# Encoder steps of ScalarE and VectorE moved later, operand sums in place, and sums taken from GpSimd to accumulating DMAs

**Profile.** How to read it: one execution, slowest core, us unless ns; L and a number is a source line. 1 busy time by engine, 2 the same in 40 slices (tenths; PEclk the granted TensorE clock), 3 DMA queues, 4 the chain that set the end, 5 groups by cost and what they waited for, 6 DMA issues and landing times. The chain is left out here.

```text
span 3265.4 us, 34435 instructions
## 1 busy us (share of the span) xinstructions
PE 2848.7 (87%) x12152; PEld 2300.8 (70%) x12152; DVE 1993.8 (61%) x2539; ACT 1093.3 (33%) x1563; POOL 928.9 (28%) x712
## 2 busy tenths in 40 slices
PE   6998889999998798979999995899979877767788
PEld 5876667778776576868888884777767656555666
DVE  2488756744587657642222124989956999999344
ACT  3333353224333443222211120433343334333354
POOL 2254334102443616000000000110116666666200
PEclk9999999999999899989999998999989889888899
DMA  8754438677743456654333337999942111122431
GB/s 237 175 155 141 115 96 197 205 227 184 180 151 112 114 140 144 217 171 193 137 146 138 157 136 188 206 222 205 234 150 75 39 39 45 39 71 98 152 108 45
DMA packets 200293, 472.20 MB, mean 145 GB/s; under 512 B 19762, under 2 KB 87346, under 8 KB 186100
## 3 DMA queue, kind: packets, MB, share of 16 engines
q1 hardware_dynamic: 177888, 371.86, 37.0%
q0 software_dynamic: 15088, 50.68, 9.1%
q10 hardware_dynamic: 7204, 48.24, 3.6%
HBM read 372.15 MB, written 98.57 MB: 144 GB/s over the span
## 5 line engine op out<-in xcount | busy, mean ns | idle before, releaser
L51 PE MATMUL enc_acc<-enc_b_hi,enc_w_hi 128*128 128x512 f32 x1792 | 723.4, 404 | 149.8 <-DVE enc_w_lo L559 140.3
L52 PE MATMUL enc_acc<-enc_b_lo,enc_w_hi 128*128 128x512 f32 x1792 | 711.6, 397 | 0.0
L53 PE MATMUL enc_acc<-enc_b_hi,enc_w_lo 128*128 128x512 f32 x1792 | 710.7, 397 | 0.0
L51 PEld LDWEIGHTS enc_acc<-enc_b_hi,enc_w_hi 128*128 128x128 f32 x1792 | 345.1, 193 | 255.2 <-issue 109.4
L559 DVE TENSOR_TENSOR enc_w_lo<-enc_w_raw,enc_w_hi 128x1024 fp32r<-128x1024 f32 x224 | 349.9, 1562 | 235.8 <-ACT enc_w_hi L444 235.6
L53 PEld LDWEIGHTS enc_acc<-enc_b_hi,enc_w_lo 128*128 128x128 f32 x1792 | 344.7, 192 | 74.5
L52 PEld LDWEIGHTS enc_acc<-enc_b_lo,enc_w_hi 128*128 128x128 f32 x1792 | 345.8, 193 | 71.2 <-issue 1.0
L444 ACT ACTIVATE enc_w_hi<-enc_w_raw 128x1024 fp32r<-128x1024 f32 x224 | 235.1, 1050 | 335.8 <-DVE enc_w_raw L554 161.4
L51 PE MATMUL sup_bank<-sup_w_hi,sup_a_hi 128*128 128x512 f32 x512 | 220.4, 430 | 111.0 <-POOL sup_a_lo L1346 90.0
L410 POOL DMA_DIRECT2D enc_w_raw<-in_w_enc x96 | 85.7, 898 | 647.7 <-DMA enc_w_raw<-in_w_enc 645.0
L820 DVE TENSOR_SCALAR proj_stage_d<-proj_acc,proj_b_col 128x512 f32<-128x512 f32 x64 | 43.6, 744 | 289.0 <-PE proj_acc L53 289.0
(11 more groups left out here) (189 smaller groups left out, 5329.8 us busy)
## 6 DMA issues: line engine op xcount, KB each, us to landing
enc_w_raw<-in_w_enc SPq DMA_DIRECT2D x288, 512.0 KB, 4.3
enc_w_raw<-in_w_enc POOLq DMA_DIRECT2D x96, 512.0 KB, 6.4
qkv<-proj_stage_d SPq DMA_DIRECT2D x32, 1024.0 KB, 3.9
attn_kk<-qkv SPq DMA_DIRECT2D x64, 512.0 KB, 16.6
qkv<-proj_stage_a ACTq DMA_DIRECT2D x24, 1024.0 KB, 3.9
proj_s_raw<-s SPq DMA_DIRECT2D x18, 1024.0 KB, 7.7
sup_a_raw<-attn SPq DMA_DIRECT2D x68, 256.0 KB, 3.3
s<-enc_block SPq DMA_DIRECT2D x64, 256.0 KB, 5.3
```

The lines of the kernel that those rows point to most:

```text
L51: nc.tensor.matmul(out, ah, bh, start=first, stop=False)
L52: nc.tensor.matmul(out, ah, bl, start=False, stop=False)
L53: return nc.tensor.matmul(out, al, bh, start=False, stop=last)
```

**Old kernel.**

| what | value |
|---|---|
| median of 3 runs | 3267.26 us (3265.35 to 3267.8) |
| time of the profiled execution, and its span | 3267.16 us, 3265.4 us |
| TensorE matmul, busy | 2848.7 us (87%) |
| VectorE, busy | 1993.8 us (61%) |
| ScalarE, busy | 1093.3 us (33%) |
| GpSimd, busy | 928.9 us (28%) |
| encoder matmuls, high by high (L51), low by high in b (L52), in w (L53) | 1792 of each |
| encoder matmuls' last stretch | 185 of them in 1400 to 1500 us, none after |

**Computes.**

```python
def enc(W1, b1, g, be, W2, b2):
    h = gelu(_ln(x @ W1.T + b1, g, be), approximate=False)
    return (h @ W2.T + b2).reshape(Bsz, N, D)          # x: 1024 x 2048, W1 and W2: 2048 x 2048, float32
sr = enc(er_W1, er_b1, er_g1, er_be1, er_W2, er_b2)
si = enc(ei_W1, ei_b1, ei_g1, ei_be1, ei_W2, ei_b2)
...
```

**Modification.** The steps of ScalarE and VectorE are laid out anew: evictions of the first four banks go from steps 5 to 7 to steps 6 to 8, those of the second four from steps 9 to 11 to steps 10 to 13, and the activation operands are prepared at step 7 and steps 0 to 2 instead of 5 to 7 and 0. Sums of activation quadrants are made in place. Twelve of the twenty for each g are accumulating DMAs within the chip's SBUF, issued by GpSimd, and eight, the subtractions, stay GpSimd `tensor_tensor`. All sums for the statistics become accumulating DMAs, two for each of seven steps, after ScalarE has copied the first tile. The first product's weights are loaded in two parts and added by VectorE. The raw weights have five slots in place of four, and stores are issued five steps behind in place of three.

```diff
-        SLOTS, RAWS, WS, LEAD = 4, 4, 3, 3
+        SLOTS, RAWS, WS, LEAD, ADDS, LAG = 4, 5, 3, 3, 3, 5
...
-        b_tmp = m.sb("b_tmp", [P, 2, HALF])
...
         W_OF = [("A21", "A22", ALU.add), ("A22",), ("A11", "A12", ALU.add), ("A11", "A22", ALU.add),
                 ("A12", "A22", ALU.subtract), ("A21", "A11", ALU.subtract), ("A11",)]
...
-        B_OF = [("B11",), ("B21", "B11", ALU.subtract, None), ("B22",), ("B11", "B22", ALU.add, None),
-                ("B21", "B22", ALU.add, "B21"), ("B11", "B12", ALU.add, "B11"), ("B12", "B22", ALU.subtract, "B22")]
+        B_OF = [("B11", None), ("B21", ("B21", "B11")), ("B22", None), ("B22", "B11"),
+                ("B21", "B22"), ("B11", "B12"), ("B22", ("B11", "B22"))]
...
-        EVICT_AT = {1: (0,), 2: (1, 2), 3: (3,)}
+        EVICT_AT = ({6: (0, 1), 7: (2,), 8: (3,)}, {10: (0,), 11: (1,), 12: (2,), 13: (3,)})
...
+            return 8 * g + (4 if p == M3 else 0) + kp + 1
+        def additions_b(g, p):
+            return 3 * g + 1 + (M1, M7, M6).index(p)
+        def added(g, p):
+            return W_OF[p][-1] == ALU.add and (g, p) != (0, 0)
+        def raws(g, p):
+            return 1 if added(g, p) or len(W_OF[p]) == 1 else 2
+        def upto(g, p, count):
...
-        STATS_AT = [{(0, M7, 2): (0, 1), (0, M7, 3): (2,), (0, M7, 4): (3,), (0, M6, 0): (4,), (0, M6, 1): (5,),
-                     (0, M6, 3): (6,), (0, M6, 4): (7,)},
-                    {(0, M3, 7): (0, 1), (1, M2, 0): (2, 3), (1, M2, 3): (4, 5), (1, M2, 4): (6, 7)}]
+        STATS_AT = [{(0, M7, 3): (0,), (0, M7, 4): (1,), (0, M7, 5): (2,), (0, M7, 7): (3,), (0, M6, 0): (4,), (0, M6, 1): (5,),
+                     (0, M6, 4): (6,), (0, M6, 6): (7,)},
+                    {(0, M3, 7): (0,), (1, M2, 0): (1,), (1, M2, 1): (2,), (1, M2, 2): (3,), (1, M2, 4): (4,), (1, M2, 5): (5,),
+                     (1, M2, 6): (6,), (1, M2, 7): (7,)}]
         STAT_MM = [(0, M6, 7), (1, M2, 7)]
-        ROOT_AT = [(0, M3, 0), (1, M4, 0)]
+        ROOT_AT = [(0, M3, 1), (1, M4, 1)]
         NORMS = [["C11"] * 4 + ["C21"] * 4, ["C22"] * 4 + ["C12"] * 4]
-        NORMS_AT = [{(0, M3, 1): 0, (0, M3, 2): 1, (0, M3, 3): 2, (0, M3, 4): 3,
-                     (1, M2, 1): 4, (1, M2, 2): 5, (1, M2, 3): 6, (1, M2, 4): 7},
-                    {(1, M4, 1): 0, (1, M4, 2): 1, (1, M4, 3): 2, (1, M4, 4): 3,
-                     (1, M5, 1): 4, (1, M5, 2): 5, (1, M5, 3): 6, (1, M5, 4): 7}]
+        NORMS_AT = [{(0, M3, 2): 0, (0, M3, 3): 1, (0, M3, 4): 2, (0, M3, 5): 3,
+                     (1, M2, 1): 4, (1, M2, 3): 5, (1, M2, 4): 6, (1, M2, 5): 7},
+                    {(1, M4, 2): 0, (1, M4, 3): 1, (1, M4, 4): 2, (1, M4, 5): 3,
+                     (1, M5, 2): 4, (1, M5, 3): 5, (1, M5, 4): 6, (1, M5, 5): 7}]
         def norm_order(half):
...
@@ -241,27 +240,23 @@
                 for p in range(PRODUCTS):
                     for i in range(ITEMS):
                         yield g, p, i
-            for i in range(4):
+            for i in range(6):
                 yield GEMMS, 0, i
         def evictions(g, p, i):
-            if i in EVICT_AT:
-                gg, pp = before(g, p)
-                if gg >= 0:
-                    return gg, pp, 1, EVICT_AT[i]
-            elif i - 4 in EVICT_AT and g < GEMMS:
-                return g, p, 0, EVICT_AT[i - 4]
+            for fg in range(2):
+                for gg, pp, ii in ((g, p, i), (*before(g, p), i + ITEMS)):
+                    if 0 <= gg < GEMMS and ii in EVICT_AT[fg]:
+                        return gg, pp, fg, EVICT_AT[fg][ii]
             return None
         def preparing(g, p, i):
-            if i == 0 and (g, p) != (0, 0) and g < GEMMS:
-                return g, p, 3
-            if i >= 5:
-                gg, pp = after(g, p)
-                if gg < GEMMS:
-                    return gg, pp, i - 5
+            if i < 3 and (g, p) != (0, 0) and g < GEMMS:
+                return g, p, i + 1
+            if i == 7 and after(g, p)[0] < GEMMS:
+                return *after(g, p), 0
             return None
...
-                back = (g * 7 + p) * 8 + i - 3
+                if (g, p, i) == (1, M6, 0):
+                    sp.wait_ge(b_lo_done, pair(1, M7, 3) + 1)
+                    load_x(2, "B11")
+                if (g, p, i) == (1, M6, 7):
+                    for kp in range(4):
+                        sp.wait_ge(b_added[kp], 16 * additions_b(1, M6))
+                    load_x(2, "B22")
+                if (g, p, i) == (1, M3, 6):
+                    sp.wait_ge(b_sum, sums_b(1, M3, 3))
+                    load_x(2, "B21")
+                if (g, p, i) == (2, M2, 0):
+                    sp.wait_ge(b_lo_done, pair(1, M3, 3) + 1)
+                    load_x(2, "B12")
+                back = (g * 7 + p) * 8 + i - LAG
...
             def sum_b(g, p, kp):
-                x, y, op, place = B_OF[p]
-                ready(g, x, kp)
-                ready(g, y, kp)
-                if place is None:
-                    if kp or p == M1 or g:
-                        gg, pp, kk = (g, p, kp - 1) if kp else (g, M4, 3) if p == M1 else (g - 1, M1, 3)
-                        pool.wait_ge(b_lo_done, pair(gg, pp, kk) + 1)
-                    to = b_tmp[:]
+                name, how = B_OF[p]
+                if isinstance(how, str):
+                    if p == M1:
+                        pool.wait_ge(b_lo_done, pair(g, M5, kp) + 1)
+                        ready(g, how, kp)
+                    elif p == M7:
+                        pool.wait_ge(b_lo_done, pair(g, M4, kp) + 1)
+                    else:
+                        pool.wait_ge(b_sum, sums_b(g, M4, kp))
+                        ready(g, how, kp)
+                    if additions_b(g, p) > 1:
+                        pool.wait_ge(b_added[kp], 16 * (additions_b(g, p) - 1))
+                    nc.gpsimd.dma_start(two(g, name, kp), two(g, how, kp), accum_op=ALU.add).then_inc(b_added[kp], 16)
+                    return
+                if p == M4:
+                    ready(g, "B11", kp)
+                    ready(g, "B21", kp)
                 else:
-                    pool.wait_ge(b_lo_done, pair(g, M1, 0))
-                    pool.wait_ge(b_sum, sums_b(*{M7: (g, M1, 3), M6: (g, M7, 3), M3: (g, M6, 3)}[p]))
-                    to = two(g, place, kp)
-                nc.gpsimd.tensor_tensor(to, two(g, x, kp), two(g, y, kp), op).then_inc(b_sum, 1)
+                    pool.wait_ge(b_added[kp], 16 * additions_b(g, M6))
+                    pool.wait_ge(b_lo_done, pair(g, M1, kp) + 1)
...
                 n = norm_number(g, half)
                 if not j:
                     return
-                for which in range(2):
-                    at = 14 * n + 2 * (j - 1) + which
-                    if which:
-                        pool.wait_ge(sq_done, 8 * n + j + 1)
-                    else:
-                        final(g, half, j)
-                    if j == 1:
-                        if not which:
-                            final(g, half, 0)
-                            p = (M7, M3)[half]
-                            pool.wait_ge(b_lo_done, pair(g, p, 3) + 1)
-                        a, b = (sq[0], sq[1]) if which else (two(g, *STATS[half][0]), two(g, *STATS[half][1]))
-                    else:
-                        pool.wait_ge(acc_done, at - 1)
-                        a, b = (acc2, sq[j % 2]) if which else (acc, two(g, *STATS[half][j]))
-                    nc.gpsimd.tensor_tensor(acc2 if which else acc, a, b, ALU.add).then_inc(acc_done, 1)
+                if j == 1:
+                    pool.wait_ge(sq_done, 9 * n + 2)
+                else:
+                    pool.wait_ge(tile_added[0], 16 * (7 * n + j - 1))
...
-                if g < GEMMS and added(p):
+                if g < GEMMS and added(g, p):
                     r, k = raw_index(g, p, i), additions(g, p, i)
                     pool.wait_ge(raw_landed[r % RAWS], 16 * (r // RAWS + 1))
-                    if k >= 2:
-                        pool.wait_ge(raw_added[k % 2], 16 * (k // 2))
-                    nc.gpsimd.dma_start(in_slot(r), block_of(g, p, i, 1), accum_op=ALU.add).then_inc(raw_added[k % 2], 16)
+                    if k >= ADDS:
+                        pool.wait_ge(raw_added[k % ADDS], 16 * (k // ADDS))
...
                             stats(first, half, j)
                 gg, pp = after(g, p)
-                if gg < GEMMS and len(B_OF[pp]) > 1:
-                    if B_OF[pp][3] is None:
-                        if i >= 4:
-                            sum_b(gg, pp, i - 4)
-                    elif i < 4:
-                        sum_b(gg, pp, i)
+                if gg < GEMMS and B_OF[pp][1] and i >= 4:
+                    sum_b(gg, pp, i - 4)
...
                     act.wait_ge(b_sum, sums_b(g, p, kp))
-                    of = b_tmp[:] if B_OF[p][3] is None else two(g, B_OF[p][3], kp)
+                elif g % 2:
+                    act.wait_ge(gelu_done, gelu_of(g, name, kp))
```

(150 more changed lines are left out.)

**Forecast.** The prediction took the encoders as bound by TensorE, idle 140.3 us behind the weights' low parts. Recovering two thirds, 94 us, gave 3267 - 94 = 3173 us, range 3115 to 3245.

**Outcome.** New time over old: 0.9657, so faster.

| | before | after |
|---|---|---|
| median | 3267.53 us (4 runs) | 3156.07 us (4 runs, 3152.59 to 3158.57) |
| ratio, 95% interval | 1 | 0.9657, 0.9641 to 0.9674 |
| span of the profiled execution | 3265.4 us | 3153.7 us |
| first and last encoder matmul begin | 20.2 and 1441.4 us | 13.1 and 1327.6 us |

The kernel became 111 us faster. The first matmul of the encoders begins at 13.1 us instead of 20.2 and the last at 1327.6 instead of 1441.4, so the encoders end 114 us earlier. The phases behind them take what they took, about 1825 us in each kernel. So the whole outcome lies in the encoders.

A forecast was written before the change was run, and what follows sets the result against it.

The forecast's parts named there:

- TensorE's waits for the low parts bound the encoders: Encoders: TensorE idles 140.3 us in 74 waits for the weights' low part; at most about 210 us could come back.
- both causes named: Encoder waits for weights' low parts: VectorE slowed by GpSimd computing, and evictions holding up weights that could already be prepared.
- VectorE slows while GpSimd computes: Weights' low part in the encoders: mean 1562 ns over 224, some 79 us above 1.21 us each.
- Evictions a step later free the next weights: Encoder steps: evictions come when TensorE has finished those banks, no longer holding up preparable weights; no separate size given.
- Two thirds of the 140.3 us come back, 94 us: Encoders: two thirds of TensorE's low-part waits recovered, 94 us, as subtractions, normalisation and accumulating DMAs keep the rest.
- The accumulating DMAs of the statistics take about 45 us in a chain: Encoder statistics: seven DMAs in a row at 6.4 us, about 45 us, near the 43 us of fourteen GpSimd sums.
- The slower outcome that the forecast held against itself: Four norms: late statistics DMAs make GpSimd delay weight additions, 20 us more each, about 3347 us; chance of slower 0.09.

**Why the prediction was right, and which of its steps were not.**

**Cause of the outcome.** The kernel fell from 3267.5 to 3156.1 us (ratio 0.9657, 0.9641 to 0.9674) because TensorE, which bounds the encoders, waits far less for the engines that prepare its split operands (ScalarE the high part, VectorE the low part): 62.2 us in place of 129.4, apart from the first wait, and it multiplies faster between the waits. Two parts of the change did it, and they help each other. ScalarE prepares the activation operands at steps where they no longer stand in front of the next weights, and most of GpSimd's sums, which hold up VectorE, became DMAs. A gain here is the distance of the ratio from 1, times 3267 us:

| kernel | ratio to before | gain |
|---|---|---|
| new layout of the steps alone, GpSimd still making the sums | 0.9889 | 36 us |
| sums as accumulating DMAs and in place, old layout | 0.9845 | 51 us |
| both (the change) | 0.9657 | 112 us |
| the change with all sums between tiles made by GpSimd | 0.9883 | 38 us |

Taken out of the full change one at a time, the layout costs 61 us and the DMAs 74 us. Each without the other they gain 36 and 51 us, 87 of the 112. The 51 us hold the earlier start of the first product too, about 7 us.

**TensorE's waits for the low parts bound the encoders, and both causes named were to be relieved: held.** The forecast was 94 us of gain and 3173 us. The waits for the weights' low part went from 140.3 us in 74 waits to 20.9 us in 4, and the encoders end 114 us earlier. The phases behind them take as long as before.

**VectorE slows while GpSimd computes: held.** The forecast read it from one low part of 3.04 us beside another of 1.21. With 104 useless GpSimd sums that no other engine waits for, added to the kernel after, the time rose by 36 us, and the mean of the weights' low part from 1326 to 1500 ns. So GpSimd's work on its own holds VectorE up. With the real sums on GpSimd the cost is 74 us, and the trace of that run has a low part of 27.12 us under twelve GpSimd sums in a row, with TensorE idle for 17.5 us, and another of 26.02 us with TensorE idle for 16.4:

```profile
117.96 4.38 DVE L564 TENSOR_TENSOR enc_w_lo<-enc_w_raw,enc_w_hi 128x1024 fp32r<-128x1024 f32 x1 [3.62 <-ACT enc_w_hi L446]
...
161.48 9.38 DVE L564 TENSOR_TENSOR enc_w_lo<-enc_w_raw,enc_w_hi 128x1024 fp32r<-128x1024 f32 x1 [3.62 <-ACT enc_w_hi L446]
...
1228.84 26.02 DVE L564 TENSOR_TENSOR enc_w_lo<-enc_w_raw,enc_w_hi 128x1024 fp32r<-128x1024 f32 x1 [3.62 <-ACT enc_w_hi L446]
```

The median of this operation is 1226 ns in that run too; the mean of 1985 ns hides that the loss sits mostly in a few very long ones. An engine two items ahead has some 11 us of lead (an estimate: an item is 24 matmuls of 0.2257 us, 5.4 us). TensorE did not wait behind the low parts of 4.38 and 9.38 us, and it did behind those of 27.12 and 26.02. The two long ones explain 34 us of idle time, near the 38 us by which the real sums cost more than the scattered useless ones. That this is all of the rest was argued from the trace, not isolated. Nor are these 34 us a loss that the kernel before had: its longest low part took 10.8 us. The series of twelve belongs to the new layout with in-place sums on GpSimd, so 74 us is what the DMAs are worth in the kernel after, and with the old layout the DMAs and the sums in place together gain 51.

The evictions of VectorE, which read one tile of SBUF and one of PSUM, kept a mean of 678 to 680 ns in all of these runs, with GpSimd busy or not; in the kernel before, the longest of the 256 took 689 ns. The Trainium skill, page SBUF — State Buffer, section "Who interferes with whom", says that a VectorE instruction with two SBUF inputs contends with a GpSimd instruction that reads SBUF, and that one with at most one SBUF input, outside the two-port modes, does not. This case's traces agree on both (27.12 us against 1.21; 678 against 680 ns).

**Evictions a step later free the next weights: wrong, as far as it was tested.** This was the mechanism that the forecast gave for the layout. With the preparation of the activation operands alone put back to steps 5 to 7 and 0, the kernel after loses 65 us (0.9856), all that the layout is worth, and the evictions and normalisation put back with it made no difference that can be measured (0.9845). The step that counts is the preparation: at step 5 ScalarE's high part waits for TensorE to finish item 4, and the weights of the next step stand behind it in program order. ScalarE waited 446.2 us for TensorE in front of the activation operands in that run, and 4.7 us for anything in the kernel after. The evictions put back alone, with the new preparation, were not run. The page of the kernel before showed the wait (count, busy, mean | idle before, releaser):

```profile
L463 ACT ACTIVATE enc_b_hi<-enc_block 128x1024 fp32r<-128x1024 f32 x80 | 84.6, 1059 | 284.0 <-PE enc_acc L53 284.0
```

ScalarE stood 284.0 us behind TensorE in front of these copies, and only 14.6 us, in 4 waits, in front of its evictions. The forecast read neither.

**Two thirds of the 140.3 us come back, 94 us: near, partly by luck, with a term left out.** Without the first wait, which is the kernel's start, TensorE's waits in the encoders went from 129.4 us (149.6 less 20.2) to 62.2 (75.3 less 13.1): 67 us, about half. The waits for the low part fell by more than the forecast said, but waits for evictions (23.1 us) and for the statistics' DMAs (31.3 us) arose. The start, whose 20.2 us the forecast counted among the 140.3, gave 7 us. So the net of the waits was below the 94, and what brought the gain above it is a term that the forecast put at nothing. The remaining 40 of the 114 us are pace: the encoders' length less waits is 1291.8 us before and 1252.3 after for 5376 matmuls, 0.2403 and 0.2329 us each, where TensorE undisturbed needs 0.2257. Part of that is the granted clock after a stall. Around the 17.5 us of idle time in the run with all sums on GpSimd (length, TensorE busy and matmuls, granted clock):

```profile
541.50:559.00 17.50, 0.07 (x1) 0.57 0.00 0
559.00:563.00 4.00, 3.94 (x9) 0.50 0.59 168
563.00:567.00 4.00, 4.00 (x16) 0.83 0.63 225
567.00:571.00 4.00, 4.00 (x20) 1.00 0.12 18
```

After the idle stretch TensorE runs at 0.50, which is 1.2 GHz, and is back at 1.00, 2.4 GHz, within 8 us. In these 8 us it began 24 matmuls, and in the 8 us behind them 35: the stall cost about 2.5 us more than its own length. The Trainium skill, page TensorE: Matmul & The Clock Gate, section "Part 1: The HAM clock gate (the "warmup" mystery)", describes these same two levels, half rate when idle and full when busy; the trace shows both. But the clock is the smaller part of the 40 us, by an estimate from the granted clock read in stretches of 4 us: the encoders spend about 88 us at the lower level before (idle time included) and 69 after, and 19 us less at half the clock are worth 10 us at most. What gave the other 30 us is not shown.

**The accumulating DMAs of the statistics take about 45 us in a chain: too small, at little cost.** Each of the seven steps issues two, one for each of two accumulators, and they land in 8.5 and 9.4 us (medians of 28 each) and not 6.4. In the first encoder's second chain the first is issued at 333.4 us, the last at 392.2, and TensorE goes on at 401.1: 68 us. TensorE waits for them 31.3 us in two places, a wait that the kernel before does not show. With these sums on GpSimd in the kernel after it still waits 26.2 us in two places. So the cost of the DMAs' slowness is about 5 us. The rest belongs to the new steps of the statistics or to the new form of their chain, which were not separated; with the layout alone, where the sums keep their form and nearly their steps, TensorE does not wait for them. The slower outcome that the forecast held against itself, weight additions late behind waiting statistics, did not come: the weights' accumulating DMAs landed in 7.7 us instead of 6.4, and ScalarE waited 3.6 us in all for weights from a DMA, where it had waited 92.5.

**What to carry to other kernels.**

When several engines walk the same steps, put each piece of work at the step where its slot is free as far ahead as that of its neighbours. To find the misplaced one, look on an engine that seems idle for the group that waits longest for the bounding engine while other work stands behind it. Look at the longest instances of a VectorE operation with two inputs in SBUF, and not only at its mean, and ask which GpSimd instructions lie over them. An accumulating DMA that takes three and a half times as long as the GpSimd sum (10.8 us against some 3.05) can be the better choice, if nothing waits for it closely, as it was here.

**What the runs showed of the hardware that was not expected.**

A VectorE `tensor_tensor` with both inputs in SBUF can be held through a whole series of GpSimd instructions, not only through one: 27.12 us across twelve sums, though one GpSimd sum ended and the next began about every 2.4 us. The twelve sums took 28.1 us. Over the whole of that run, GpSimd's sums have means of 2810 to 3062 ns.

An accumulating DMA of 512 KB from SBUF to SBUF landed in 10.8 us (median of 104), against 7.7 us for one of the same size from memory into SBUF in the same kernel. By use, the 48 operand sums landed in 12.6 us and the statistics' in 8.5 and 9.4 (medians).
